# Decoder kernel on one core: an earlier request for the exponential's table, and five roundings of the first self-attention tiles moved from VectorE to ScalarE

## The chip, the cores and the metric

The kernel runs on one core of a Trainium2 chip, in one launch. The metric is the device time of that launch in microseconds, as a median of several runs. ACT is ScalarE, DVE VectorE, PE TensorE, POOL GpSimd, SP the engine that issues nearly all DMAs. Each engine works through its own list of instructions in order; semaphores tie them together.

## What is computed

Two decoder layers on 512 tokens (2 x 256) of width 512, with layer norm before every block and a residual after it:

```python
x = x + autocorrelation(ln(x))
x = x + fake_quant(ln(x)) @ fake_quant(ctx)
x = x + mx_feed_forward(ln(x))     # silu(gate) * up, then down
x = x + self_attention(ln(x))      # 32 query heads, 8 key heads, rotary, 512 cached keys
x = x + cross_attention(ln(x))     # 16 query heads, 4 key heads
x = x + mixture_of_experts(ln(x))  # top 2 of 8
```

The change lies at the end of the feed-forward and in the first units of the self-attention.

## The kernel before, in words

Products in the attention stages keep float32 accuracy by splitting each operand in two: `hi` is the value rounded to TensorE's fp32r form, `lo` is the remainder `raw - hi`, and PE sums hi·hi, hi·lo and lo·hi (`product`, lines 1834 to 1836). So each key, query, weight or probability tile needs one rounding (hi) and one subtraction (lo) before PE may use it.

**Feed-forward.** It works on four rows r = 0 to 3 of 128 tokens. For each, ACT takes the Silu of the gate (`gate_tanh`, L852; rows 2 and 3 are done inside the iterations of rows 0 and 1), moves the transposed inner rows out of PSUM (`inner_transposed`, L858), rounds four cached key blocks and one query weight, and moves the result of the down projection out (`down_out`, L880). In the last iteration PE also makes the new values (L1797), which ACT moves out in `new_values_out1` (L874). After the loop and the last of these, ACT evaluates a four-column exponential whose result is not used (L908): it makes the exponential's table load there, ahead of the softmax.

**Between the stages.** DVE normalises rows 2 and 3 (L1122), PE transposes them (L1623), ACT and DVE move the transposes out in `transposed(1)` (ACT L718 for blocks 0 and 2, DVE L1140 for 1 and 3), ACT rounds the four blocks (L724, HTH), DVE subtracts (L1144, HTL). PE meanwhile makes the first key tile (L1808), which reads the unsplit transposes of the first two rows, and then waits for all four HTL (`ht_lo`) before it makes the first query tile (`project_q`, L1834 to 1836).

**First tiles.** The self-attention's first group needs four key tiles and four query tiles, in the order of `FIRST_TILES`. Each goes through the same steps: PE makes it, ACT scales it by the cosine (`first_cos`, L921), DVE adds the sine parts in two instructions (`rotate`, L1411 and L1413, which raise `q_raw`), DVE rounds (`split_rows`, L1419, raises `q_hi`) and DVE subtracts (L1421, raises `q_ready`). The first three (`BEGUN`) are made ahead of the group; tiles p = 3 to 7 (k1, q2, q3, k2, k3) are made inside units u = 0 to 4 of the first group.

**A unit** is one head and 128 queries. The order of the engines' lists in unit u of the first group is written out by hand. PE: scores of unit u + 2, six transposes of the probabilities of unit u (L1965), a first tile or, from u = 5, the next group's query tile, and from u = 6 the values' product. ACT: two moves of transposed probabilities with rounding (`PTH`, L966), `first_cos`, the exponential of unit u + 2 (L951), then at u = 0 and 3 the rounding of a query weight (`weight_hi`, L735), at u = 4 that of the values (VSH, L985). DVE: row maximum of unit u + 2 (L1429), two subtractions for the probabilities (PTL, L1479), the reciprocal of the row sum (L1434), then the rotation, rounding and subtraction of the first tile. POOL normalises the probabilities (L673) and subtracts for the weights (L658) and values (L678).

At u = 5 PE's next query tile waits until `q_raw` shows that the last first tile has been rotated; the transposes of unit u wait until DVE has finished the PTL of unit u - 1.

Of the kernel before, what the change touches and what calls it, by code (L numbers as in the profile page):

```python
# [18 lines left out]
ALU, ACT, AX = mybir.AluOpType, mybir.ActivationFunctionType, mybir.AxisListType  # L19
# [4 lines left out]
RT = TOK // P  # L24
# [42 lines left out]
FIRST_TILES = (("k", 0), ("q", 0), ("q", 1), ("k", 1), ("q", 2), ("q", 3), ("k", 2), ("k", 3))  # L67
FIRST_BANKS = (4, 5, 6, 7, 6, 7, 6, 7)
BEGUN = 3
# [3 lines left out]
def decoder_kernel(nc, x, ctx, ctx_t, qscale, wgu, wd, dft, idft, nyq, freqs, wq1, wk1, wv1, wo1,  # L73
                   kcache, vcache, block_idx, wq2, wk2, wv2, wo2, gate_w, expert_w, out):
    es = ExitStack()
    with es:
        def sb(name, shape, dt=F32):
            return es.enter_context(nc.sbuf_tensor(name, shape, dt))

        def sem(name):  # L80
            return es.enter_context(nc.semaphore(name))
# [12 lines left out]
        minus_half = sb("minus_half", [P, RT])  # L94
# [36 lines left out]
        gate_e = sb("gate_e", [P, RT])  # L131
# [9 lines left out]
        def parts_at(name, address, n, rows=P):  # L141


            return nc.alloc_sbuf_tensor_at(name, [rows, n], FR, offset=address)[:, :].bitcast(F32)
# [22 lines left out]
        KNH = parts_at("KNH", base2 + 16384, 2048).rearrange("p (g t) -> p g t", g=KV1)  # L167
# [15 lines left out]
        KN = at(16384, 2048).rearrange("p (g t) -> p g t", g=KV1)  # L183
# [58 lines left out]
        QTH = parts_at("QTH", base + 102400, 2048).rearrange("p (j t) -> p j t", j=GH)  # L242
# [24 lines left out]
        QT = at(133120, 2048).rearrange("p (j t) -> p j t", j=GH)  # L267
# [15 lines left out]
        def bank(n):  # L283
            return PS[:, n, :]
# [29 lines left out]
        s = {n: sem(n) for n in names}  # L314
# [75 lines left out]
        def fr(ap):  # L390
            return ap.bitcast(FR)
# [320 lines left out]
        def _(act):  # L712
# [167 lines left out]
                act.activation(X[:, r, :], bank(7), ACT.Copy).then_inc(s["down_used"], 1)  # L880

            for r in range(RT):
                if r == RT - 1:
                    for k in range(KT):
                        act.wait_ge(s["ht0_psum"], k + 1)
                        act.activation(HT[:, k, 0:S], bank(k)[:, 0:S], ACT.Copy).then_inc(s["ht0_ready"], 1)
                    down_out(RT - 2)
                    new_values_out1(0)
                    new_values_out1(1)
                inner_transposed(r, 0)  # L890
                if r + 2 < RT:
                    gate_tanh(r + 2)
                elif r == RT - 1:
                    new_values_out1(2)
                inner_transposed(r, 1)
                if r == 0:
                    act.wait_ge(s["spilled"], 32)
                    act.wait_ge(s["kc_in"], 16 * NSEL)
                for b in ((0,), (4,), (8, 12), ())[r]:
                    act.activation(fr(KCH[:, b:b + 4]), KC[:, b:b + 4], ACT.Copy).then_inc(s["kch_ready"], 1)  # L900
                act.wait_ge(wq_in[r], 16)
                weight_hi(WQ[:, r], WQH[:, r])
                if r != RT - 2:
                    down_out(r)
            new_values_out1(3)

            act.wait_ge(s["consts"], 2)
            act.activation(gate_e[:], minus_half[:], ACT.Exp).then_inc(s["act_chain"], 1)  # L908

            def rope_cos(n, table):  # L910

                act.wait_ge(s["q_psum"], n + 1)
# [3 lines left out]
            def first_cos(p):  # L916

                act.wait_ge(s["q_psum"], p + 1)
                if p:
                    act.wait_ge(s["q_raw"], p)  # L920
                act.activation(QTMP, bank(FIRST_BANKS[p]), ACT.Copy,  # L921
                               scale=(rope_k if FIRST_TILES[p][0] == "k" else rope_q)[:, 0:1]).then_inc(s["q_cos"], 1)

            def attention(first, groups, rotated, hd, new_values_out, prepare):
                tiles = PK if first else GH
                q_out, q_hi, v_out = (Q_OUT2, Q_HI2, V_OUT2) if first else (Q_OUT, Q_HI, V_OUT)
# [22 lines left out]
                def exps(U, slot, pair):  # L949
                    act.wait_ge(s["nmax_ready"], U + 1)  # L950
                    act.activation(PR[:, slot, :], SC[pair][:, 0:KEYS], ACT.Exp, bias=nmax[:, slot:slot + 1],  # L951
                                   accum_out=psum_exp[:, slot:slot + 1]).then_inc(s["exp_done"], 1)

                def group(g, tail, last):
                    for u in range(UNITS):
                        U = UNITS * g + u
                        if first and not tail and u - 1 in NEW_V_UNITS:
                            new_values_out(NEW_V_UNITS[u - 1])
                        if tail and u == (2 if first else 1):
                            head_out(g - 1, GH - 1)  # L960
                        if not tail and u == 4:
                            act.wait_ge(s["vn_out0"], 64 if first else 32)
                            act.wait_ge(s["vn_out1"], 64 if first else 32)
                        for half in range(2):
                            act.wait_ge(s["pt_psum"], 2 * U + half + 1)
                            act.activation(fr(PTH[:, (u // 4) % 2, 3 * half:3 * half + 3, u % 4 * P:(u % 4 + 1) * P]),  # L966
                                           bank(B_PT[half])[:, 0:3 * P].rearrange("p (k c) -> p k c", k=3),
                                           ACT.Copy).then_inc(s["pt_hi"], 1)
                        if tail and u == (4 if first else 0):
                            queries_out(g, tiles - 1)  # L970
                        if not first and not tail and BEGUN + u < len(FIRST_TILES):
                            first_cos(BEGUN + u)
                        if u in q_out and not last:
                            queries_out(g + 1, q_out[u])
                        if u in v_out:
                            head_out(g, v_out[u])
                        if not (last and u >= UNITS - 2):
                            exps(U + 2, (u + 2) % 4, u % 2)
                        if tail and u == (4 if first else 2):
                            queries_hi(g, tiles - 1)  # L980
                        if u in q_hi and not last:
                            queries_hi(g + 1, q_hi[u])
                        if not first and u == (2 if tail else 4):
                            act.wait_ge(s["vr_in"], 16 * (g + 1))
                            act.activation(fr(VSH), VS1, ACT.Copy).then_inc(s["v_hi"], 1)  # L985
                        if first and u == (3 if tail else 4):
                            for i, (a, b) in enumerate(V2_PIECES):
                                act.wait_ge(s["vr_in"], 16 * KV1 + 48 * (g - KV1) + 16 * 3)
                                act.activation(fr(VH2[:, a:b, :]), VR2[i], ACT.Copy).then_inc(s["v_hi"], 1)
                        if WQ_SPLIT.get(u, GH) < tiles and not last:  # L990
                            j = WQ_SPLIT[u]
                            act.wait_ge(wq_in[j], 16 * (g + 2))
                            weight_hi((WQ2 if first else WQ)[:, j], WQH[:, j], heads_done(first, j))
                        if u in WO_SPLIT:
                            j = WO_SPLIT[u]
                            rows = slice(0, hd if j == GH - 1 else P)
                            act.wait_ge(s["wo_in"], 16 * (g + 1))
                            weight_hi(WO[rows, j], WOH[rows, j])
# [11 lines left out]
                n = 2 if first else 1  # L1010
# [64 lines left out]
        def _(dve):  # L1075
# [337 lines left out]
                dve.scalar_tensor_tensor(dst[64:128, :], bank(bk)[0:64, :], table[0:64, 1:2], QTMP[64:128, :],  # L1413
                                         ALU.mult, ALU.add).then_inc(s["q_raw"], 1)

            def split_rows(n, lo, raw, hi, heads=1):

                dve.wait_ge(s["q_raw"], n + 1)
                dve.tensor_copy(fr(hi), raw).then_inc(s["q_hi"], heads)  # L1419
                dve.wait_ge(s["q_hi"], n + 1)  # L1420
                dve.tensor_tensor(fr(lo), raw, hi, ALU.subtract).then_inc(s["q_ready"], heads)  # L1421

# [99 lines left out]
            def first_rows(p):  # L1522
                kind, n = FIRST_TILES[p]
                if kind == "k":
                    dst, hi, lo = (k[:, 2 * n:2 * n + 2, :].rearrange("p g t -> p (g t)") for k in (KN, KNH, KNL))
                else:
                    dst, hi, lo = (q[:, n, :] for q in (QT, QTH, QTL))
                if p == 0:
                    dve.wait_ge(s["spilled"], 32)
                rotate(p, FIRST_BANKS[p], dst, rope_k if kind == "k" else rope_q)  # L1530
                split_rows(p, lo, dst, hi)

            for p in range(BEGUN):
                first_rows(p)
# [11 lines left out]
            for h in range(KV2):  # L1546
                dve.wait_ge(s["vn_ev"], 4 + h + 1)
                raw, hi, lo = (k[:, h, :, CTX:KEYS] for k in (EK, EKH, EKL))
# [677 lines left out]
```

## Time and profile before

| | us |
|---|---|
| median of 3 runs | 1201.78 (1201.77 to 1203.25) |
| the profiled execution, its own time | 1202.33 |
| its span, first to last instruction | 1200.1 |
| PE busy in the span | 1114.4 (93%) |
| DVE, ACT, POOL busy | 875.7, 604.9, 489.7 |

In a timeline each line has a start, a busy time, the engine, the kernel's line, the operation, what it writes and reads, and in brackets how long the engine had stood idle and who ended that. Neighbouring instructions of one kind are merged ("x4"), and an instruction can start a tenth of a microsecond before the recorded end of the one ahead of it. In the chain of work that ended last, "issue" is time for which the profile shows no releaser.

### The profile page before, as it was taken

What the parts mean: (1) busy time and instruction counts of PE and PEld (TensorE: products, weight loads), DVE (VectorE), ACT (ScalarE), POOL (GpSimd) and SP (SyncE); (2) the same over time, 40 slices, a digit from 0 to 9 for tenths busy, and PEclk for the clock granted to TensorE, in tenths of its full rate; (3) what the DMA queues carried; (4) which work ended last, traced back from release to release, by engine and by line L of the source; (5) the groups of instructions that cost most, each with busy time, mean ns of one, the idle gap of its engine ahead of it and who ended that gap; (6) DMA issues with size and microseconds to landing.
All of it is one profiled execution on the core that took longest, in us unless ns stands there. A gap on an engine that the chain in (4) does not pass through costs nothing.

```text
span 1200.1 us, 17819 instructions
## 1 busy us (share of the span) xinstructions
PE 1114.4 (93%) x5934; PEld 891.7 (74%) x5934; DVE 875.7 (73%) x1480; ACT 604.9 (50%) x1231; POOL 489.7 (41%) x360
## 2 busy tenths in 40 slices
PE   3977867898999999999999999999899999989998
PEld 2433333377888888888888888787888889888887
DVE  6999988769868777787868777647676676655444
ACT  2523443345656656565646565543665655552110
POOL 2370000124655545464646555452656565550000
PEclk9788988899999999999999999999999999999999
DMA  8364144220010011111010100141103020211231
GB/s 322 125 220 140 53 154 165 76 84 18 19 58 27 23 52 31 52 31 44 26 57 17 41 16 14 62 140 34 54 19 91 18 86 4 50 55 48 70 105 70
DMA packets 41813, 83.12 MB, mean 69 GB/s; under 512 B 10211, under 2 KB 18916, under 8 KB 38564
## 3 DMA queue, kind: packets, MB, share of 16 engines
q1 hardware_dynamic: 40164, 77.24, 19.7%
q0 software_dynamic: 1600, 5.24, 1.4%
q8 instruction: 29, 0.48, 0.2%
q14 instruction: 20, 0.16, 0.0%
HBM read 71.59 MB, written 10.22 MB: 68 GB/s over the span
## 4 chain that ended last, share of the span: by engine, by line
PE 77%; DVE 12%; ACT 4%; issue 3%; POOL 2%; DMA 1%; SPq 0%; ACTq 0%; DVEq 0%; POOLq 0%
PE PS L1834 21%; PE PS L1836 20%; PE PS L1835 20%; PE PS L1965 9%; PE PS L1797 1%; PE PS L1641 1%; ACT arena L951 1%; PE PS L1623 1%; PE PS L1781 1%; ACT PTH L966 1%; DVE arena L1263 1%; PE PS L1692 1%; PE PS L1808 1%; DMA arena<-in_ctx 1%; PE PS L1750 1%
## 5 line engine op out<-in xcount | busy, mean ns | idle before, releaser
L673 POOL TENSOR_TENSOR arena<-arena,rsum 128x768 f32<-128x768 f32 x192 | 283.3, 1476 | 371.7 <-DVE rsum L1434 371.7
L966 ACT ACTIVATE PTH<-PS 128x384 fp32r<-128x384 f32 x384 | 168.0, 490 | 252.4 <-PE PS L1965 251.9
L1429 DVE TENSOR_REDUCE nmax<-PS 128x1 f32<-128x768 f32 x192 | 183.0, 953 | 117.2 <-PE PS L1836 116.1
L1479 DVE TENSOR_TENSOR PTL<-PS,PTH 128x384 fp32r<-128x384 f32 x384 | 194.5, 547 | 7.9 <-ACT PTH L966 7.2
L951 ACT ACTIVATE arena<-PS,nmax 128x768 f32<-128x768 f32 x192 | 174.2, 908 | 40.3 <-DVE nmax L1429 40.2
L1965 PE MATMUL PS<-identf,arena 128*128 128x128 f32 x1152 | 158.7, 273 | 7.4 <-DVE PTL L1479 3.7
L1965 PEld LDWEIGHTS PS<-identf,arena 128*128 128x128 f32 x1152 | 130.2, 140 | 11.0 <-POOL arena L673 5.5
L1834 PE MATMUL PS<-PTH,VSH 128*128 128x512 f32 (+1 forms) x198 | 81.0, 409 | 2.4 <-DVE OTL L1450 2.0
L658 POOL TENSOR_TENSOR WQL<-arena,WQH 128x512 fp32r<-128x512 f32 x44 | 57.2, 1302 | 60.2 <-ACT WQH L735 60.2
L1836 PE MATMUL PS<-PTH,VSL 128*128 128x512 f32 (+1 forms) x198 | 76.4, 386 | 0.0
L1834 PE MATMUL PS<-WOH,OTH 128*128 128x512 f32 (+1 forms) x180 | 74.2, 412 | 2.1 <-DVE OTL L1450 2.0
L1834 PE MATMUL PS<-HTH,WQH 128*128 128x512 f32 x176 | 73.6, 418 | 2.8 <-issue 2.8
L1835 PE MATMUL PS<-PTL,VSH 128*128 128x512 f32 (+1 forms) x198 | 76.0, 384 | 0.0
L1434 DVE RECIPROCAL rsum<-psum_exp 128x1 f32<-128x1 f32 x192 | 31.5, 164 | 58.9 <-ACT arena L951 51.5
L1835 PE MATMUL PS<-WOL,OTH 128*128 128x512 f32 (+1 forms) x180 | 71.0, 394 | 0.0
L1836 PE MATMUL PS<-WOH,OTL 128*128 128x512 f32 (+1 forms) x180 | 70.8, 394 | 0.0
L658 POOL TENSOR_TENSOR WOL<-arena,WOH 128x512 fp32r<-128x512 f32 (+1 forms) x48 | 69.8, 1454 | 0.0
L1836 PE MATMUL PS<-HTH,WQL 128*128 128x512 f32 x176 | 69.6, 396 | 0.0
L1835 PE MATMUL PS<-HTL,WQH 128*128 128x512 f32 x176 | 69.5, 395 | 0.0
L1444 DVE TENSOR_TENSOR QTL<-arena,QTH 128x512 fp32r<-128x512 f32 x37 | 62.3, 1685 | 9.6 <-ACT QTH L943 9.6
L1834 PE MATMUL PS<-PTH,VH 128*96 128x256 f32 x192 | 57.0, 297 | 3.5 <-DVE OTL L1450 3.5
L1836 PE MATMUL PS<-PTH,VL 128*96 128x256 f32 x192 | 54.5, 284 | 0.0
(274 smaller groups left out, 2559.2 us busy)
## 6 DMA issues: line engine op xcount, KB each, us to landing
arena<-in_wo SPq DMA_DIRECT2D x12, 1024.0 KB, 4.8
arena<-in_wq SPq DMA_DIRECT2D x44, 256.0 KB, 2.6
arena<-in_expert_w SPq DMA_DIRECT2D x8, 1024.0 KB, 4.8
arena<-in_wgu SPq DMA_DIRECT2D x11, 512.0 KB, 4.4
arena<-v_dram SPq DMA_DIRECT2D x8, 384.0 KB, 3.4
arena<-in_wd SPq DMA_DIRECT2D x4, 704.0 KB, 4.7
arena<-in_ctx SPq DMA_DIRECT2D x4, 512.0 KB, 3.5
arena<-in_ctx_t SPq DMA_DIRECT2D x2, 1024.0 KB, 10.7
```

The lines of the kernel that those rows point to most:

```text
L658: pool.tensor_tensor(fr(lo), raw, hi, ALU.subtract).then_inc(s["w_ready"], heads)
L673: pool.tensor_tensor(PR[:, u % 4, :], PR[:, u % 4, :], rsum[:, u % 4:u % 4 + 1].broadcast_to([P, KEYS]), ALU.mult).then_inc(s["pn_ready"], 1)
L951: act.activation(PR[:, slot, :], SC[pair][:, 0:KEYS], ACT.Exp, bias=nmax[:, slot:slot + 1], accum_out=psum_exp[:, slot:slot + 1]).then_inc ...
L966: act.activation(fr(PTH[:, (u // 4) % 2, 3 * half:3 * half + 3, u % 4 * P:(u % 4 + 1) * P]), bank(B_PT[half])[:, 0:3 * P].rearrange("p (k ...
L1429: dve.tensor_reduce(nmax[:, slot:slot + 1], SC[pair][:, 0:KEYS], AX.X, ALU.max, negate=True)\
L1434: dve.reciprocal(rsum[:, slot:slot + 1], psum_exp[:, slot:slot + 1]).then_inc(s["rsum_ready"], 1)
L1444: dve.tensor_tensor(fr(QTL[:, j, :]), QT[:, j, :], QTH[:, j, :], ALU.subtract)\
L1479: dve.tensor_tensor(fr(PTL[:, (u // 4) % 2, ks, cols]), bank(B_PT[half])[:, 0:3 * P].rearrange("p (k c) -> p k c", k=3), PTH[:, (u // 4) % ...
L1834: pe.matmul(out, fr(xh), fr(yh), start=start, stop=False)
L1835: pe.matmul(out, fr(xh), fr(yl), start=False, stop=False)
L1836: return pe.matmul(out, fr(xl), fr(yh), start=False, stop=stop)
L1965: mm = pe.transpose(bank(B_PT[half])[:, k * P:(k + 1) * P], PR[:, u % 4, c * P:(c + 1) * P], identf[:])
```

## The change

On ACT the four-column exponential moves from behind the feed-forward's loop to the start of iteration r = 2, without its wait for the constants. For the first tiles p = 3 to 7 the rounding moves from DVE to ACT: a new `first_hi`, called behind the exponential of the unit, waits for the tile's rotation and rounds it; DVE's `split_rows` then only waits for `q_hi` and subtracts.

```diff
             for r in range(RT):
+                if r == RT - 2:
+                    act.activation(gate_e[:], minus_half[:], ACT.Exp).then_inc(s["act_chain"], 1)
                 if r == RT - 1:
...
             new_values_out1(3)
-            act.wait_ge(s["consts"], 2)
-            act.activation(gate_e[:], minus_half[:], ACT.Exp).then_inc(s["act_chain"], 1)
...
+            def first_hi(p):
+                kind, n = FIRST_TILES[p]
+                if kind == "k":
+                    raw, hi = (k[:, 2 * n:2 * n + 2, :].rearrange("p g t -> p (g t)") for k in (KN, KNH))
+                else:
+                    raw, hi = QT[:, n, :], QTH[:, n, :]
+                act.wait_ge(s["q_raw"], p + 1)
+                act.activation(fr(hi), raw, ACT.Copy).then_inc(s["q_hi"], 1)
...
                             exps(U + 2, (u + 2) % 4, u % 2)
+                        if not first and not tail and BEGUN + u < len(FIRST_TILES):
+                            first_hi(BEGUN + u)
...
-            def split_rows(n, lo, raw, hi, heads=1):
-                dve.wait_ge(s["q_raw"], n + 1)
-                dve.tensor_copy(fr(hi), raw).then_inc(s["q_hi"], heads)
+            def split_rows(n, lo, raw, hi, heads=1, rounded=False):
+                if not rounded:
+                    dve.wait_ge(s["q_raw"], n + 1)
+                    dve.tensor_copy(fr(hi), raw).then_inc(s["q_hi"], heads)
                 dve.wait_ge(s["q_hi"], n + 1)
                 dve.tensor_tensor(fr(lo), raw, hi, ALU.subtract).then_inc(s["q_ready"], heads)
...
-                split_rows(p, lo, dst, hi)
+                split_rows(p, lo, dst, hi, rounded=p >= BEGUN)
```

## Rows read from the trace of the kernel before

**Rows 1.** The profile page, part 4: the chain's shares by engine.

```profile
PE 77%; DVE 12%; ACT 4%; issue 3%; POOL 2%; DMA 1%; SPq 0%; ACTq 0%; DVEq 0%; POOLq 0%
```

**Rows 2.** Chain of work, 205 to 330 us: start, length, what.

```profile
248.57 1.49 issue
```

**Rows 3.** Timeline of PE, 225 to 262 us.

```profile
250.05 0.47 PE L1834 MATMUL PS<-HTH,WQH 128*128 128x512 f32 x1 [1.49 <-issue]
```

**Rows 4.** Timeline of DVE, 225 to 262 us.

```profile
244.93 0.75 DVE L1140 COPY HT<-PS 128x256 f32<-128x256 f32 x2 [0.53 <-PE PS L1623]
247.34 2.50 DVE L1144 TENSOR_TENSOR HTL<-HT,HTH 128x512 fp32r<-128x512 f32 x4 [1.66 <-ACT HTH L724]
```

**Rows 5.** Timeline of ACT, 225 to 262 us.

```profile
244.13 0.60 ACT L874 ACTIVATE arena<-PS 128x512 f32<-128x512 f32 x1 [2.84 <-PE PS L1797]
244.75 1.28 ACT L908 ACT_TABLE_LOAD   x1
...
246.15 0.64 ACT L718 ACTIVATE HT<-PS 128x256 f32<-128x256 f32 x2
246.68 2.19 ACT L724 ACTIVATE HTH<-HT 128x512 fp32r<-128x512 f32 x4
...
253.11 0.69 ACT L921 ACTIVATE arena<-PS,rope_q 128x512 f32<-128x512 f32 x1 [3.67 <-PE PS L1836]
```

**Rows 6.** Timeline of ACT, 165 to 226 us.

```profile
207.74 1.34 ACT L852 ACTIVATE arena<-PS 128x1408 f32<-128x1408 f32 x1 [1.31 <-PE PS L1750]
...
217.47 1.02 ACT L858 ACTIVATE arena<-PS 128x1024 bf16<-128x1024 bf16 x1 [3.24 <-PE PS L1772]
```

**Rows 7.** Timeline of DVE, 262 to 305 us.

```profile
267.99 1.49 DVE L1419 CAST KNH<-arena 128x512 fp32r<-128x512 f32 x1
...
270.12 0.95 DVE L1429 TENSOR_REDUCE nmax<-PS 128x1 f32<-128x768 f32 x1
...
278.70 0.43 DVE L1419 CAST QTH<-arena 128x512 fp32r<-128x512 f32 x1
279.17 0.69 DVE L1421 TENSOR_TENSOR QTL<-arena,QTH 128x512 fp32r<-128x512 f32 x1
279.77 0.95 DVE L1429 TENSOR_REDUCE nmax<-PS 128x1 f32<-128x768 f32 x1
...
289.42 2.04 DVE L1419 CAST KNH<-arena 128x512 fp32r<-128x512 f32 x1
...
300.89 1.74 DVE L1444 TENSOR_TENSOR QTL<-arena,QTH 128x512 fp32r<-128x512 f32 x1 [0.36 <-ACT QTH L943]
```

**Rows 8.** Timeline of POOL, 262 to 305 us.

```profile
267.91 1.28 POOL L658 TENSOR_TENSOR WQL<-arena,WQH 128x512 fp32r<-128x512 f32 x1
```

**Rows 9.** Timeline of ACT, 262 to 305 us.

```profile
266.08 0.65 ACT L735 ACTIVATE WQH<-arena 128x512 fp32r<-128x512 f32 x1
268.40 0.88 ACT L966 ACTIVATE PTH<-PS 128x384 fp32r<-128x384 f32 x2 [1.66 <-PE PS L1965]
...
300.24 0.62 ACT L943 ACTIVATE QTH<-arena 128x512 fp32r<-128x512 f32 x1
```

**Rows 10.** Chain of work, 286 to 300 us: start, length, what.

```profile
287.22 0.92 PE PS L1965 x6
288.15 1.34 issue
...
293.57 0.10 issue
293.67 0.92 PE PS L1965 x6
...
297.74 0.66 PE PS L1965 x6
```

**Rows 11.** By stretch: PE, PEld, DVE, ACT, POOL busy; then clock, DMA share, GB/s.

```profile
193.00:205.00 12.00, 11.28 (x54) 5.59 (x55) 9.80 (x9) 4.30 (x6) 1.76 (x1) 0.77 0.23 71
...
287.00:294.00 7.00, 5.33 (x27) 4.17 (x27) 6.74 (x10) 3.04 (x7) 3.26 (x2) 1.00 0.05 11
```

## The prediction

> **What bounds the kernel now.** I read the views in this order: the page's chain of work, then that chain in the stretch that the change touches, then the engines' timelines around each place where PE is not the link.
>
> The chain is PE for 77%, DVE for 12%, ACT for 4% and "issue" for 3% [rows 1]. A gain on ACT or DVE therefore counts only where PE is waiting for them. The change touches two such places. The first lies behind the feed-forward: the chain has 1.49 us of "issue" at 248.57 [rows 2], and PE stands idle just as long before the first query product at 250.05 [rows 3]. The view names no releaser, but the code does: PE waits there for all four HTL. DVE's four subtractions run from 247.34 to 249.84, 0.21 before PE's start, and were themselves released by ACT's HTH [rows 4]. ACT could not begin the transposes' moves until 246.15, because the table load stood in its list from 244.75, behind a move that ended at 244.73 [rows 5].
>
> The second place is units 0 to 4 of the self-attention's first group. There DVE is the link: each first tile is rounded and subtracted by DVE before the next row maximum, and the exponential, the next rotation and PE's next work follow from that. The key tile's rounding takes 1.49 us where a query tile's takes 0.43 [rows 7], for the same 128 x 512 elements. It starts 0.08 after a POOL subtraction that lasts from 267.91 to 269.19 and ends 0.29 after it [rows 8]. So three of the five roundings (two of 1.49, one of 2.04) stand behind a POOL instruction. PE pays at u = 5: the chain shows 1.34 of "issue" at 288.15, the wait for the last rotation, and at 293.67 six transposes that take 0.92, against 0.66 at 297.74 where nothing holds them [rows 10].
>
> **The change, part by part.**
>
> *The table request in row 2.* The last Silu is at 207.74; before the first move of row 2, at 217.47, ACT has been idle for 3.24 us, waiting for PE [rows 6]. Load and exponential took from 244.75 to the next start at 246.15, so 1.40 [rows 5]. They fit into that idle time with 1.84 to spare, and cost nothing. Without that cover they would cost up to 1.40 in the feed-forward, where PE and the down projection follow directly. The dropped wait for constants costs nothing either: the constants are written at the start of the program.
>
> *Its removal behind the feed-forward.* DVE's first move of a transposed block started at 244.93, released by PE's transpose of block 1 [rows 4]. Block 0 is one of eight transposes earlier, so ACT can start at about 244.81 (estimate: 0.12 earlier; ACT is free at 244.73). Instead of 246.15 that is 1.34 earlier. HTH, HTL and PE's start follow: HTL would end at 249.84 - 1.34 = 248.50, DVE being free from 245.68 [rows 4], and PE could start 0.21 later, at 248.71, 0.14 after its key product. The next links keep the gain. ACT's cosine of the first query tile starts at 253.11, released by PE [rows 5]; it comes at 251.77. DVE's work on the first key tile moves forward with the key product's end at the latest, and does not stand in the way. **Part one: 1.34.** The bounds are 1.49, the whole gap, and 0, if that gap is not the wait for HTL.
>
> *The rounding, per tile* (times from here on are those of before, not yet moved by part one). The trace has ACT doing this same rounding later: 0.62 at 300.24, with DVE's subtraction starting 0.03 after its end [rows 9, 7]. DVE's list from the start of the rounding to the next row maximum takes 270.12 - 267.99 = 2.13 for a key tile and 279.77 - 278.70 = 1.07 for a query tile; subtraction to maximum is 0.60 of that [rows 7]. With ACT it is 0.01 (a handover in place of the gap between two DVE instructions) + 0.62 + 0.04 + 0.60 = 1.27. So a key tile gains 0.86 and a query tile loses 0.20.
>
> Here a rule speaks against the change: the Trainium skill, Perfetto Trace Analysis, section Optimizing Scalar/DVE Operations, says an operation that either engine can do is faster on DVE if DVE has a performance mode for it. The trace agrees for the undisturbed case, 0.43 against 0.62. By that rule alone all four links would lose and part two would be a loss of about a microsecond. I take the trace's durations with the POOL instruction in the way.
>
> *What moves behind the waiting ACT.* `first_hi` holds ACT until the rotation is done. Queued behind it are the weight's rounding (u = 0 and 3), the values' rounding (u = 4), and the next unit's PTH, cosine and exponential. In unit 0 ACT would finish the tile at 267.95 + 0.04 + 0.62 = 268.61; then follow, each overlapping its predecessor by about 0.1, the weight's 0.65, PTH's 0.88 and the cosine's 0.69 [rows 9, 5], so the exponential can start at 270.40. DVE's maximum allows it at 270.25. Loss 0.15, at u = 1; the same happens at u = 4, 0.16. Where no weight is queued (u = 1 and 2) ACT needs 1.26 from the rounding's end to the exponential, DVE 0.04 + 0.60 + 0.98 = 1.62 by its subtraction and maximum, so ACT is not late. PTH itself comes late by 0.66 in unit 1, but DVE needs it only after its maximum, and PE only in the next unit. The weight's POOL subtraction moves with the weight to about 0.58 after the tile's rounding, when DVE's subtraction of 0.69 is nearly done; one of them waits 0.15 at most. SP, its DMAs and POOL's normalisation are passed by nothing.
>
> *Sum up to the last rotation:* 0.86 - 0.15 - 0.20 - 0.20 + 0.86 - 0.16 = 1.01, say 1.04 without rounding each step. PE's query product at u = 5 follows the rotation, so it gains that. Tile 7's own rounding (2.04) is behind the rotation; without it DVE's PTL of unit 5 ends near 291.6, before PE's scores end at 293.57 - 1.04 = 292.53. The 0.10 wait and the longer transposes (0.92 - 0.66 = 0.26) [rows 10] go too: 0.36. What is late next is PE itself. **Part two: 1.04 + 0.36 = 1.40.** Its bounds: at best every link gains as if ACT were never late, 1.7; at worst the POOL wait returns on the subtraction, a loss of 1.1 (first rival).
>
> *Sum:* 1.34 + 1.40 = 2.74. The profiled execution's own time is 1202.33 (span 1200.1 and 2.23 around it), which gives 1199.6. It stands 0.55 above the median of the runs, so for the median 1201.78 - 2.74 = **1199.0**. From u = 6 on PE has no gap until the groups' loop, so I expect the gain to last to the end.
>
> **The rivals.**
>
> *The POOL wait moves to the subtraction.* At 300.89 a subtraction from the same buffers takes 1.74 instead of 0.69 [rows 7]. If POOL's instructions stand in its way in the first units too, each key tile loses 0.86 - 1.05 = -0.19, each query tile still 0.20, ACT's lateness 0.31: part two becomes -1.1, the total gain 0.25: 1201.5. Against it: POOL's weight subtraction cannot start before ACT's weight rounding, which now follows the tile. The Trainium skill, SBUF — State Buffer, section Who interferes with whom, says that a VectorE instruction with two SBUF inputs and a GpSimd instruction that reads SBUF exclude each other, whichever starts first; by that rule this rival turns on the order alone. Rows 7 agree that such a subtraction can be stretched.
>
> *The gap at 248.57 is not HTL's.* Then part one gives nothing and part two stays: 1201.78 - 1.40 = 1200.4. For it speaks "issue" without a releaser; against it the 0.21 between HTL's end and PE's start. That a second table load appears (the change not doing what it says) would end here as well; all moves behind the load of before needed none.
>
> *ACT becomes the link of units 1 to 4.* If its lateness is about 0.35 more per unit than I reckon, part two vanishes and part one stays: 1200.4. ACT's own idle time of 1.66 before PTH [rows 9] is what `first_hi` uses up.
>
> *Slower: the clock falls at u = 5.* In 193 to 205 us, after PE had idled, the granted clock was 0.77; in 287 to 294 it is 1.00 although PE was idle between its transposes and the query product [rows 11, 10]. In the changed order those two idles become about 1.05 and 1.55, the second 0.21 longer than now. If the lower of the two levels (1.2 instead of 2.4 GHz) is granted there, the query product and the scores, 4.08 from 289.49 to 293.57, take up to twice that: 1199.0 + 4.1 = 1203.1, slower by 1.3. It decides if PE's work of u = 5 starts at the low level.
>
> **How the numbers follow.** Forecast 0.61, POOL wait 0.12, gap not HTL's 0.10, ACT the link 0.12, clock 0.05. The forecast's own range is 1198.2 to 1200.0: 0.2 either way for the handovers, the rest the spread of the runs (1.5 between lowest and highest before). The range to 1201.3 takes in the two rivals at 1200.4; it leaves out the clock, most of the POOL wait, and tails. A measurement of this kernel can tell about 0.2%, or 2.4 us, from no change. The forecast lies 0.3 beyond that line, so about three quarters of it, and a little of the rivals by spread, count as faster: 0.48. Slower by over 0.2% needs 1204.2, the clock together with a failed part: 0.04. The rest, 0.48, is the same.
>
> **What would show it.** Right: the table load near 214.3 and ACT's L858 of row 2 still waiting for PE; L718 directly behind PE's transposes; no idle of over 0.3 on PE between the key and the query product; five ACT roundings of about 0.62 in units 0 to 4, each followed at once by a DVE subtraction of about 0.69; the query product of u = 5 about 2.4 earlier than 289.49, and 2.7 at the values' product of u = 6. Wrong: subtractions above 1 us; an ACT row that DVE's reciprocals wait for longer; a clock below 1.00 after 287; or a gain that is there at 295 us and gone at the end.

## The result: 0.2% faster, near the forecast, with one clock fall traded for another in the profiles

The changed kernel takes 1200.07 us (median of 20 runs, 1198.47 to 1201.96), the kernel before 1203.16 in the runs beside it. Two of the 20 runs of before, of 1619 and 2836 us, are left out of the ratio. The ratio is 0.9978, interval 0.9971 to 0.9985, so a gain of about 2.65 us (the two medians differ by 3.09); 2.74 was forecast, and 1199.0 for a median before of 1201.78. 1200.07 lies just above the forecast's own range of 1198.2 to 1200.0. The profiled execution took 1200.18 (span 1198.3) against 1202.33 (span 1200.1): 1.8 of the gain lies in the span, from the first to the last instruction, and 0.35 around it.

The profile of after, page part 1 (busy time, share, instructions) and the chain's shares, which answer to [rows 1]:

```profile
PE 1108.7 (93%) x5934; PEld 889.1 (74%) x5934; DVE 871.1 (73%) x1475; ACT 606.6 (51%) x1236; POOL 490.1 (41%) x360
...
PE 78%; DVE 11%; ACT 5%; issue 3%; POOL 2%; DMA 1%; SPq 0%; ACTq 0%; DVEq 0%; POOLq 0%
```

DVE has lost one point of the chain, ACT and PE have gained one each; the bound is as it was. Next the timeline of ACT, 204 to 262 us, against [rows 5, 6]:

```profile
214.60 0.60 ACT L880 ACTIVATE X<-PS 128x512 f32<-128x512 f32 x1 [2.71 <-PE PS L1793]
215.22 1.28 ACT L884 ACT_TABLE_LOAD   x1
216.51 0.20 ACT L884 ACTIVATE gate_e<-minus_half 128x4 f32<-128x4 f32 x1
218.44 1.02 ACT L858 ACTIVATE arena<-PS 128x1024 bf16<-128x1024 bf16 x1 [1.72 <-PE PS L1784]
...
245.10 0.60 ACT L874 ACTIVATE arena<-PS 128x512 f32<-128x512 f32 x1 [2.84 <-PE PS L1809]
245.78 0.66 ACT L718 ACTIVATE HT<-PS 128x256 f32<-128x256 f32 x2
246.33 2.19 ACT L724 ACTIVATE HTH<-HT 128x512 fp32r<-128x512 f32 x4
```

The load has moved to row 2, where ACT still waits 1.72 for PE behind it, and L718 follows the last move after 0.08. The timeline of PE, 204 to 262 us, against [rows 3]:

```profile
245.91 3.62 PE L1820 MATMUL PS<-HT,arena 128*128 128x256 f32 x16
249.70 0.47 PE L1846 MATMUL PS<-HTH,WQH 128*128 128x512 f32 x1 [0.17 <-issue]
```

And the timeline of DVE there, against [rows 4]:

```profile
246.99 2.50 DVE L1155 TENSOR_TENSOR HTL<-HT,HTH 128x512 fp32r<-128x512 f32 x4 [0.34 <-ACT HTH L724]
```

The gap of 1.49 ahead of the first query product is 0.17. In the profile of before the key product starts at 244.95. The 0.96 by which after is later there comes from the feed-forward ahead of the moved load (the Silu at 207.74 in before is at 208.71 in after); over the thirteen profiles on record the key product starts anywhere from 243.86 to 246.16. So stretches are compared from that product on. In units 0 to 2, the timelines of ACT and of DVE (256 to 300 us) answer to [rows 9] and [rows 7]:

```profile
267.66 0.63 ACT L931 ACTIVATE KNH<-arena 128x512 fp32r<-128x512 f32 x1 [1.78 <-DVE arena L1424]
268.20 0.61 ACT L735 ACTIVATE WQH<-arena 128x512 fp32r<-128x512 f32 x1
268.72 0.85 ACT L975 ACTIVATE PTH<-PS 128x384 fp32r<-128x384 f32 x2
269.46 0.69 ACT L920 ACTIVATE arena<-PS,rope_q 128x512 f32<-128x512 f32 x1
270.03 0.91 ACT L960 ACTIVATE arena<-PS,nmax 128x768 f32<-128x768 f32 x1
```

```profile
265.92 0.16 DVE L1446 RECIPROCAL rsum<-psum_exp 128x1 f32<-128x1 f32 x1 [0.80 <-ACT arena L960]
...
268.32 0.69 DVE L1433 TENSOR_TENSOR KNL<-arena,KNH 128x512 fp32r<-128x512 f32 x1 [0.70 <-ACT KNH L931]
268.93 0.95 DVE L1441 TENSOR_REDUCE nmax<-PS 128x1 f32<-128x768 f32 x1
...
271.06 0.16 DVE L1446 RECIPROCAL rsum<-psum_exp 128x1 f32<-128x1 f32 x1 [0.25 <-ACT arena L960]
...
276.08 0.16 DVE L1446 RECIPROCAL rsum<-psum_exp 128x1 f32<-128x1 f32 x1
```

ACT's rounding takes 0.63, DVE's subtraction 0.69 with no POOL wait in it, and the weight, PTH and cosine queue up behind the rounding, so that the reciprocal waits 0.25 for ACT. From reciprocal to reciprocal the unit takes 5.14, 5.02, 5.03, 5.14 us; before it took 5.88, 4.83, 4.83, 5.89, the first of them here (timeline of DVE, before):

```profile
266.25 0.16 DVE L1434 RECIPROCAL rsum<-psum_exp 128x1 f32<-128x1 f32 x1 [0.81 <-ACT arena L951]
...
272.13 0.16 DVE L1434 RECIPROCAL rsum<-psum_exp 128x1 f32<-128x1 f32 x1
```

Key links gain 0.74 and 0.75, query links lose 0.19 and 0.20.

At u = 5 comes what was not forecast. The timeline of PE, after:

```profile
285.69 0.92 PE L1977 MATMUL PS<-identf,arena 128*128 128x128 f32 x6 [1.17 <-DVE PTL L1491]
288.06 0.52 PE L1846 MATMUL PS<-HTH,WQH 128*128 128x512 f32 x1 [1.46 <-issue]
288.38 0.63 PE L1847 MATMUL PS<-HTL,WQH 128*128 128x512 f32 x1
...
292.02 0.39 PE L1847 MATMUL PS<-HTL,WQH 128*128 128x512 f32 x1
```

Products that last 0.40 at full speed last 0.63 until 291.8. By stretch (PE, PEld, DVE, ACT, POOL busy; clock, DMA share, GB/s), after and then before:

```profile
288.00:292.00 4.00, 3.94 (x10) 3.13 (x11) 2.65 (x5) 3.10 (x6) 2.31 (x2) 0.57 0.00 0
...
860.00:864.00 4.00, 3.85 (x30) 3.72 (x31) 1.18 (x3) 1.75 (x4) 4.00 (x4) 1.00 0.02 6
```

```profile
860.00:864.00 4.00, 3.66 (x19) 3.66 (x20) 1.28 (x3) 1.86 (x4) 3.81 (x4) 0.60 0.03 6
288.00:292.00 4.00, 2.66 (x13) 2.10 (x12) 3.92 (x4) 1.14 (x3) 3.18 (x2) 1.00 0.00 0
```

Most of that stretch ran at 1.2 GHz in after (mean granted clock 0.57, between levels of 0.5 and 1), and at 2.4 GHz in before. But before fell at 860 us, unit 7 of the cross-attention's first group, where after did not. So the spans differ by +0.96 (feed-forward), -1.31 (first gap), -1.08 (units 0 to 4), +1.21 (the fall at u = 5, less what unit 6 gained), -1.55 (no fall at 860) and -0.01 (the rest): -1.8. The question is whether the gain is the change's, or one fall less.

### The profile page after: what moved, and what is told of

It is laid out like the page before. It is cut to its first block, busy times and chain, and to the rows that moved or that the text cites. A ratio compares the mean times of both kernels' runs of the same rounds, so it can differ in the third digit from the quotient of the medians.

```text
span 1198.3 us, 17819 instructions
## 1 busy us (share of the span) xinstructions
PE 1108.7 (93%) x5934; PEld 889.1 (74%) x5934; DVE 871.1 (73%) x1475; ACT 606.6 (51%) x1236; POOL 490.1 (41%) x360
## 4 chain that ended last, share of the span: by engine, by line
PE 78%; DVE 11%; ACT 5%; issue 3%; POOL 2%; DMA 1%; SPq 0%; ACTq 0%; DVEq 0%; POOLq 0%
PE PS L1846 21%; PE PS L1848 20%; PE PS L1847 20%; PE PS L1977 9%; PE PS L1809 1%; PE PS L1653 1%; ACT arena L960 1%; ACT PTH L975 1%; PE PS L1635 1%; PE PS L1793 1%; DMA arena<-in_ctx 1%; DVE arena L1274 1%; PE PS L1704 1%; PE PS L1820 1%; PE PS L1762 1%
```

## The experiments

My theory was that both parts work as forecast, and that falls of TensorE's clock lie over them. Below, "key to query" is the stretch from the first key product to the first query product, "query to u5" from there to unit 5's query product, and "u5 to values" from there to unit 6's values' product. All three are differences of starts in the timeline of PE.

| kernel | key to query | query to u5 | u5 to values | median us | ratio to before, 95% |
|---|---|---|---|---|---|
| before | 5.10 | 39.44 | 4.85 | | |
| after | 3.79 | 38.36 | 6.06, clock fell | 1200.07 | 0.9978 (0.9971 to 0.9985) |
| table_only | 3.79 | 39.45 | 5.93, clock fell | 1203.85 | 1.0006 (0.9995 to 1.0016) |
| rounding_only | 5.11 | 38.33 | 4.50 | 1202.42 | 0.9990 (0.9975 to 1.0005) |
| weights_after | 3.79 | 37.82 | 6.05, clock fell | 1199.32 | 0.9972 (0.9960 to 0.9984) |
| kept_busy | 3.79 | 39.09 | 4.52 | 1198.59 | 0.9966 (0.9954 to 0.9979) |
| before_busy | 5.14 | 39.37 | 4.91 | 1202.08 | 1.0000 (0.9991 to 1.0009) |
| table_busy | 3.80 | 39.38 | 4.91 | 1199.26 | 0.9978 (0.9968 to 0.9988) |
| rounding_busy | 5.11 | 38.33 | 4.53 | 1198.58 | 0.9969 (0.9957 to 0.9981) |
| after_busy | 3.80 | 38.30 | 4.52 | 1199.50 | 0.9978 (0.9967 to 0.9989) |
| before_busy3 | 5.10 | 39.38 | 4.91 | 1200.56 | 0.9983 (0.9973 to 0.9993) |
| after_busy3 | 3.79 | 38.30 | 4.52 | 1197.42 | 0.9957 (0.9943 to 0.9971) |
| weights_busy3 | 3.79 | 37.79 | 4.53 | 1197.36 | 0.9958 (0.9945 to 0.9972) |

These runs fall into four groups, each with runs of before beside it. The median of before was 1203.16 beside after, 1203.20 beside `table_only`, `rounding_only`, `weights_after` and `kept_busy`, 1201.89 beside the four `_busy` and 1202.01 beside the three `_busy3`; the last seven ran on another chip than the four ahead of them. Between groups the ratios can be compared, the medians only roughly.

### Each part alone

`table_only` is the kernel before with the early request, `rounding_only` the kernel before with the five roundings on ACT:

```diff
# table_only: before, and
+                if r == RT - 2:
+                    act.activation(gate_e[:], minus_half[:], ACT.Exp).then_inc(s["act_chain"], 1)
...
-            act.wait_ge(s["consts"], 2)
-            act.activation(gate_e[:], minus_half[:], ACT.Exp).then_inc(s["act_chain"], 1)
# rounding_only: before, and
+                        if not first and not tail and BEGUN + u < len(FIRST_TILES):
+                            first_hi(BEGUN + u)
...
-                split_rows(p, lo, dst, hi)
+                split_rows(p, lo, dst, hi, rounded=p >= BEGUN)
```

> Only the table request is moved; DVE still rounds the five tiles. My theory (two independent waits of PE): the gap between the key product and the first query product shrinks from 1.49 to about 0.2, a gain of 1.3 that lasts to the end, ratio about 0.9989; the five roundings on DVE stay as before (1.49, 0.43, 0.43, 1.49, 2.04) and the transposes of unit 6 still take 0.92. Rival (the gap is not the HTL's): the gap stays near 1.5 and the time is that of before. On the clock: the kernel before had a granted clock of 1.00 from 262 to 294 us; if the fall that the changed kernel shows at 288 comes from the longer wait in unit 5 alone, this kernel shows none there.

> Only the five roundings move to ACT; the table request stays behind the feed-forward. My theory: the gap ahead of the first query product stays at 1.49; from there to the query product of unit 5 the time falls by about 1.05 (39.44 before, from 250.05 to 289.49), and by 1.4 to the values' product of unit 6 if the clock stays at 1.00, ratio about 0.9988. If the clock falls in unit 5 as in the changed kernel (twelve products at a pitch of 0.43 in place of 0.23), 1.7 of that is given back, the values' product of unit 6 comes 0.3 later than before by this part, and the ratio is about 1.000. Rival (ACT as the link): no gain at the query product of unit 5.

In the schedule each part gives its own share and nothing else: `table_only` has 1.31 less from key to query and nothing in the units, `rounding_only` 1.11 less in the units and nothing ahead of them. In the median neither shows it. All 11 runs of `table_only` lie between 1202.87 and 1204.60, on both sides of before's median of 1203.20; its profile has the low clock at u = 5, at 860 and at 1080 us. My expectation for that kernel failed there: its idle time at u = 5 is no longer than that of before, and yet the clock fell. The timelines of PE at u = 5, of `table_only`, then of `rounding_only`, then of before:

```profile
286.24 0.92 PE L1964 MATMUL PS<-identf,arena 128*128 128x128 f32 x6 [1.60 <-DVE PTL L1478]
288.50 0.77 PE L1833 MATMUL PS<-HTH,WQH 128*128 128x512 f32 x1 [1.34 <-issue]
289.07 0.63 PE L1834 MATMUL PS<-HTL,WQH 128*128 128x512 f32 x1
```

```profile
286.95 0.92 PE L1978 MATMUL PS<-identf,arena 128*128 128x128 f32 x6 [1.15 <-DVE PTL L1492]
289.33 0.47 PE L1847 MATMUL PS<-HTH,WQH 128*128 128x512 f32 x1 [1.46 <-issue]
289.64 0.39 PE L1848 MATMUL PS<-HTL,WQH 128*128 128x512 f32 x1
```

```profile
287.22 0.92 PE L1965 MATMUL PS<-identf,arena 128*128 128x128 f32 x6 [1.64 <-DVE PTL L1479]
289.49 0.47 PE L1834 MATMUL PS<-HTH,WQH 128*128 128x512 f32 x1 [1.34 <-issue]
```

Idle times of 1.60 and 1.34 came with a fall (0.77 and 0.63 for the products behind them), 1.64 and 1.34 came without one. Idle times of 1.15 and 1.46 came without one in `rounding_only`, 1.17 and 1.46 with one in after. So the length of the idle time does not by itself decide. The times of `rounding_only` fall into two groups: its 12 runs lie from 1198.3 to 1201.2 or from 1203.7 to 1204.7, with nothing between. Its profile is of a run in the lower group and has no fall in the three places. That the runs of the upper group have falls is likely, but no profile shows one of them.

### The order of ACT and POOL

The forecast put the long roundings of before down to a POOL subtraction in the way. `weights_after` leaves the rounding on DVE and only makes ACT's weight and value roundings, which release POOL's subtractions, wait until DVE has rounded the tile; the early table request is kept.

```diff
# table_only, and ahead of the weight's and the values' rounding on ACT
+                        if not first and not tail and BEGUN + u < len(FIRST_TILES):
+                            act.wait_ge(s["q_hi"], BEGUN + u + 1)
```

> The table request early, the five roundings on DVE as before, but in units 0 to 4 of the first group ACT rounds its weights and values only after DVE's rounding of the unit's tile, so that POOL's subtractions start later. My theory (the long roundings are waits for POOL): all five roundings take 0.43, each key link falls from 2.13 to 1.07, ACT is late by about 0.3 in two units, and the query product of unit 5 comes 1.5 earlier by this than with the early table alone: a total gain of about 2.9 there, 0.5 more than in the changed kernel. Rival (key tiles round slowly for their own sake, by their place in memory): three roundings stay at 1.5 to 2.0, and nothing beyond the table's 1.3 is gained.

The timeline of DVE, and under it that of POOL, of `weights_after`:

```profile
265.59 0.43 DVE L1420 CAST KNH<-arena 128x512 fp32r<-128x512 f32 x1
266.05 0.69 DVE L1422 TENSOR_TENSOR KNL<-arena,KNH 128x512 fp32r<-128x512 f32 x1
...
280.32 0.43 DVE L1420 CAST KNH<-arena 128x512 fp32r<-128x512 f32 x1
...
285.40 0.43 DVE L1420 CAST KNH<-arena 128x512 fp32r<-128x512 f32 x1
```

```profile
266.76 1.30 POOL L658 TENSOR_TENSOR WQL<-arena,WQH 128x512 fp32r<-128x512 f32 x1 [1.20 <-ACT WQH L735]
```

The three roundings that took 1.49, 1.49 and 2.04 in before take 0.43, as the two others always did, once POOL's subtraction starts behind them. That shows the cause: it is the order of the two, not the kind of tile or the engine. The Trainium skill, SBUF — State Buffer, section Who interferes with whom, says that casts can use the port pair that VectorE shares with GpSimd, that the one issued first holds it, and that issue order decides who is blocked. The trace agrees, with 0.43 against 1.49 for the same cast. The units take 37.82, which is 1.62 less than before and 0.54 less than after: with POOL out of the way DVE's 0.43 beats ACT's 0.63 and the two handovers.

### The gap at u = 5 filled

`kept_busy` is after with 11 identity products ahead of unit 5's query product, behind the same wait. Here and in the experiments below these products are unused work and write to a bank of PSUM that is free then.

```diff
# after, and
+                            if not tail and u == 5:
+                                pe.wait_ge(s["q_raw"], KPAIRS + GH - 1)
+                                for _ in range(11):
+                                    pe.matmul(bank(B_OT)[:, 0:P], identf[:], identf[:], start=True, stop=True)
```

> The changed kernel with eleven 128 x 128 products of the identity on PE in unit 5, between the transposes and the wait for the last rotation; their output is not used. My theory (PE's idle time in unit 5 lets the granted clock fall, which costs 1.7 in the profiled run of the changed kernel): the clock stays at 1.00 after 286 us, the twelve products of unit 5 have a pitch of 0.23, and the values' product of unit 6 comes 2.6 to 2.8 earlier, counted from the first query product of the stage before plus its own gain, in place of 1.2; the time is equal to or up to 1.7 below that of the changed kernel, by how often the fall happens in its runs. Rival (the fall is a matter of chance in each execution or of what came long before): the clock falls there all the same, or falls a little later.

The timeline of PE, `kept_busy`:

```profile
284.56 2.62 PE L2004 MATMUL PS<-identf 128*128 128x128 f32 x22
286.94 0.48 PE L1846 MATMUL PS<-HTH,WQH 128*128 128x512 f32 x1
287.25 0.40 PE L1847 MATMUL PS<-HTL,WQH 128*128 128x512 f32 x1
```

The 11 products show as 22 PE instructions and last 2.62, longer than the gap, so the query product came 0.73 late (39.09 against 38.36). For that reason the values' product, counted from the key product, is 2.0 ahead of before, where 2.6 to 2.8 were expected. Still the products behind run at 0.40, and u5 to values is 4.52 instead of 6.06, so the fall in the profile of after cost 1.54. The median of 1198.59 is below that of after, but the intervals of the two ratios overlap. That it is the products which keep the clock up, one profile cannot show, as `rounding_only` has no fall without them; a count over all profiles stands further down.

### Both places filled, in all four kernels

With the products split around the transposes so that they fit the gap (eleven at u = 5 where DVE rounds, nine where ACT does; `keep_busy(n)` makes n of them), and with 9 ahead of unit 7's transposes in the cross-attention's first group:

```diff
# before, table_only, rounding_only, after, each with (4 instead of 6 where the rounding is ACT's)
+                        if not first and not tail and u == 5:
+                            pe.wait_ge(s["q_raw"], KPAIRS + GH - 1)
+                            keep_busy(6)
+                        if first and not tail and u == 7:
+                            keep_busy(9)
                         pe.wait_ge(s["pn_ready"], U + 1)
...
+                            if not tail and u == 5:
+                                keep_busy(5)
```

> The kernel before with products of the identity on PE, unused, in the three longest gaps of the attention stages: eleven in unit 5 of the first group (six ahead of its transposes, five ahead of the query product) and nine in unit 7 of the cross-attention's first group, ahead of its transposes; each fits into time in which PE waits anyway. My theory (the kernel's two groups of times, near 1201.6 and 1203.5, differ by whether the clock falls in those gaps): the clock is 1.00 from 244 us to the end, and the times gather near the lower group, 1200 to 1202, ratio 0.998 to 1.000. Rival (the groups come from somewhere else, such as the feed-forward): both groups remain.

> The same products in the kernel with the early table request alone. My theory: with the clock at 1.00 the table's gain shows, 1.3 below the kernel before with the same products, near 1199.9, where without them this kernel was at 1203.85. Rival (the early request gains nothing): same as the kernel before with the products.

> The same products (four instead of six ahead of the transposes, where the gap is shorter) in the kernel with the five roundings on ACT alone. My theory: 1.4 below the kernel before with the products, near 1199.8, and one group of times in place of two (1198.3 to 1201.2 and 1203.7 to 1204.7 without them). Rival (ACT's roundings gain less than reckoned): less than 0.7 below.

> The same products (four, five and nine) in the changed kernel. My theory: the two parts add up, 2.7 below the kernel before with the products, near 1198.4, at or below the fast end of the changed kernel's own runs (1198.5 to 1202.0); the query product of unit 5 starts without delay, 0.75 earlier than with eleven products in a row. Rival (the measured gain of 2.65 of the change was mostly fewer falls of the clock): less than 1.5 below the kernel before with the products.

No profile of the four shows a fall at u = 5 or at 860, and u5 to values is 4.91 with the rounding on DVE, 4.52 with it on ACT. But `before_busy` has the ratio 1.0000, and `after_busy` that of after, 0.9978; and both groups of times remain in `before_busy`, 1201.3 to 1202.1 and 1202.9 to 1203.7, as its rival said. A third place explains the profiles: the end of the cross-attention's attention part, where PE waits 1.99 for DVE. The stretch there in `after_busy`, then in after:

```profile
1076.00:1080.00 4.00, 4.00 (x12) 3.16 (x11) 0.53 (x1) 1.91 (x2) 0.00 (x0) 0.57 0.81 340
```

```profile
1076.00:1080.00 4.00, 2.31 (x10) 1.95 (x11) 1.54 (x3) 0.75 (x2) 0.00 (x0) 1.00 0.94 344
```

From the last row sum of the cross-attention to DVE's last instruction it takes 125.01 in `after_busy` and 124.99 in `before_busy`, against 123.43 in before and after: 1.57 for that fall. `table_busy` and `rounding_busy` had none in their profiles. That would account for most of why they lie 2.8 and 3.5 below `before_busy`, where 1.3 and 1.4 were expected; `after_busy`, which fell there too, lies 2.6 below it, where 2.7 was expected. From the first key product to the last DVE instruction `table_busy` takes 949.06 and `table_only`, with its three falls, 953.21. The medians of `table_busy` and `rounding_busy` are lower than those of the unfilled kernels by 4.6 and 3.8, across two groups of runs between which before itself differs by 1.3.

### Three places filled

Seven more products, into another bank of PSUM, go to the third place (`keep_busy(7, 3)`):

```diff
# before_busy, after_busy, and weights_after with 2, 6 and 9 products in the first two places, each with
                 pe.wait_ge(s["exp_done"], UNITS * (g + 1))
                 pe.wait_ge(s["y_added"], RT * g)
+                if first:
+                    keep_busy(7, 3)
```

> The kernel before with the identity's products in three gaps: the two of the earlier runs and seven more at the end of the cross-attention, where PE waits 2.0 for its last output products and where the clock fell in three profiles. My theory (a fixed schedule plus falls of the clock in these three places and in the feed-forward): no granted clock below 1.00 from 244 us to the end; from the first key product to the last DVE instruction 950.4 (951.9 in the earlier run, less the 1.57 of the third fall); times near 1200 to 1202. Rival (falls simply move to the next gap): a fall elsewhere.

> The changed kernel with products in the three gaps. My theory: no fall after 244 us; from the first key product to the last DVE instruction 947.6, that is 2.7 to 2.8 below the kernel before with the same products, of which 1.31 ahead of the first query product, 1.1 to the query product of unit 5 and 0.35 to the values' product; times near 1197.5 to 1199.5. Rival: the difference in that stretch is below 2.

> The version meant to beat both kernels: early table request, roundings on DVE with ACT's weights behind them (weights_after), and products in the three gaps (two and six in unit 5, nine, seven). My theory: 37.8 from the first query product to that of unit 5 as in weights_after, no fall after 244 us, so that the stretch from the first key product to the last DVE instruction takes 947.1, 0.5 less than the changed kernel with the same products; times near 1197 to 1199, ratio about 0.9963. Rival (falls elsewhere, or the added products delay PE): no better than the changed kernel with products.

By stretch, `after_busy3`:

```profile
288.00:292.00 4.00, 3.75 (x17) 3.08 (x18) 2.85 (x6) 3.12 (x6) 2.29 (x3) 1.00 0.00 0
860.00:864.00 4.00, 4.00 (x33) 3.86 (x32) 2.21 (x5) 1.92 (x6) 2.84 (x3) 1.00 0.00 0
1076.00:1080.00 4.00, 3.71 (x16) 3.09 (x17) 0.14 (x1) 1.37 (x1) 0.00 (x0) 1.00 1.00 418
```

The clock is 1.00 in all three places, and so it is in the profiles of the two others. From the first key product to the last DVE instruction it is 950.63 for `before_busy3`, 947.56 for `after_busy3` and 947.31 for `weights_busy3`. Between the first two that is 3.07: 1.31 + 1.08 + 0.39 = 2.78 in the stretches that the change touches, and 0.29 elsewhere, nearly all in the cross-attention, which it does not touch. The medians differ by 3.14, the medians of the spans by 2.80 (1198.35 and 1195.55). The rest lies around the span: in every run of a kernel in which ACT rounds the five tiles the time is 1.79 to 1.90 longer than the span, in every run of the others whose span is on record 2.17 to 2.32. Why is not known. So without falls the change is worth about 2.8 us in the span and 0.38 around it.

`after_busy3` and `weights_busy3`, 1197.42 and 1197.36, beat before by more than their intervals; against after, measured in another group of runs, their intervals reach to 0.9971 and 0.9972, where its begins. Between these two the 0.5 that `weights_after` gains in the units does not show in the time: the median of its spans is 0.40 lower (1195.15), but there DVE rounds, and the longer time around the span takes that back.

The count of the falls over all thirteen profiles: at u = 5 the clock fell in 3 of the 5 without products there and in none of the 8 with them, at 860 us in 2 of 6 and none of 7, in the third place in 3 of 10 and none of 3. Together that is 8 of 21 against none of 18, so the products do keep the clock up; for the third place alone three profiles are too few to tell.

## Why the prediction was right

**The table request.** Forecast 1.34, measured 1.31. It stands in the idle time of row 2 as forecast: L858 waits for PE all the same. PE starts 0.21 behind HTL, as it did before. The rival that the gap is not HTL's falls: `table_only` closes it with nothing else changed.

**The rounding.** Forecast 1.04 to unit 5's query product (the terms as shown add up to 1.01), measured 1.08 in after and 1.11 alone. The links hold one by one: key tiles +0.74 and +0.75 with ACT's lateness in them (forecast 0.86 less 0.15 and less 0.16), query tiles -0.19 and -0.20 (forecast -0.20 each). The weight's POOL subtraction started 0.12 before the tile's subtraction ended at 269.01, as the timeline of POOL of after shows:

```profile
268.89 1.29 POOL L658 TENSOR_TENSOR WQL<-arena,WQH 128x512 fp32r<-128x512 f32 x1 [1.26 <-ACT WQH L735]
```

All five of DVE's subtractions take 0.69, so the rival of the POOL wait falls, and so does that of ACT as the link, which was late by about 0.12 in two units and in no others. The rule that spoke against the change (the Trainium skill, Perfetto Trace Analysis, section Optimizing Scalar/DVE Operations) agrees with the trace for the undisturbed cast, 0.43 against 0.63. `weights_after` shows that the gain is POOL's wait, and that leaving the rounding on DVE, with POOL's subtraction behind it, is 0.54 better still in the units.

**Unit 6.** Forecast 0.36; 0.35 in `rounding_only` and 0.39 between the kernels with three places filled. In the profile of after it lies under the fall.

**The step that failed** is "so I expect the gain to last to the end", with the clock kept for one rival of 0.05 whose price was up to 4.1. The clock fell at u = 5 in the very execution profiled, which is one of the forecast's own signs of being wrong; counted from the key product, the values' product of unit 6 is 1.18 ahead of before, not 2.7. The fall's price was 1.54, not 4.1: the level was back after nine of the twelve query products, ahead of the scores. And a fall is no property of the changed order: the profile of before has one at 860 us, that of `table_only` three.

**A term that was mis-sized** is the time around the span. The forecast kept the 2.23 of before; in after it is 1.80 to 1.88, which is 0.38 of gain that no part of the forecast has.

**What was luck.** The schedule gained 2.78, near the 2.74 forecast. That the measured 2.65 lies so near 2.74 is luck in part: with the 0.38 around the span 3.16 would be due, close to the 3.14 of the kernels with three places filled, and that falls and the start of the feed-forward, which the sum does not have, brought it back by half a us could as well have come out otherwise. I also took the spread of the runs for noise of 1.5 in all. Falls of 1.1 to 1.6 are one part of it. The start of the key product, which differs by 2.3 between profiles, is another: the profiled run of `after_busy3`, the slowest of its six at 1198.75, has no fall after 244 us but the latest key product, and that of `weights_after`, the fastest of its twelve at 1197.90, has a fall but the earliest. So it is not shown why the median of before was 1203.16 here, where the first three runs gave 1201.78, nor why the changed kernel took 1200.07, where I said 1199.0.

## What to carry to other kernels

A rounding that takes 1.5 instead of 0.4 beside a POOL instruction need not move to another engine: look first whether what releases POOL can come a little later. A change of 2 or 3 us in a kernel whose clock falls now and then is judged by stretches between two instructions of the two traces, by the time around the span, and by the runs with the falls removed from both; a median of each part alone, as with `table_only`, can show nothing of a gain that is there. A table load belongs in an idle time of ACT that PE owns.

## What the runs showed of the hardware

The granted clock falls to 1.2 GHz behind short idle times of PE inside a kernel that is 93% busy. A fall cost 1.1 to 1.6 us: at u = 5 1.54 in after (idle 1.17 and 1.46) and 1.1 in `table_only` (5.93 against 4.85 of before), 1.55 at 860 us in before (from one unit's transposes to the next 5.45 against 3.90 of after), 1.57 behind 1076 us (idle 1.99). At 860 us the idle time ahead of it was the same with a fall (before) and without (after), as the timelines of PE of before and after show:

```profile
860.34 1.13 PE L1965 MATMUL PS<-identf,arena 128*128 128x128 f32 x6 [2.31 <-POOL arena L673]
...
865.79 0.82 PE L1965 MATMUL PS<-identf,arena 128*128 128x128 f32 x6
```

```profile
860.15 0.87 PE L1977 MATMUL PS<-identf,arena 128*128 128x128 f32 x6 [2.30 <-POOL arena L673]
...
864.05 0.82 PE L1977 MATMUL PS<-identf,arena 128*128 128x128 f32 x6
```

What decides whether a given execution falls was not settled. That unused products in the gaps keep the level rests on the count of 8 falls in 21 against none in 18. The three falls of `table_only` account for the time of its profiled run (4.15 us above `table_busy` from the first key product to the last DVE instruction); why it fell in all three places, and why its 11 runs all lie high, is not explained. Nor is the time around the span, 0.38 us shorter wherever ACT rounds the five tiles.
